# Two moves in the order of work of a two-layer cross-attention kernel: a text-context product on TensorE, a low-half subtraction on VectorE

### Which function is being tuned?

```python
text_probs = softmax(einsum('bqc,bkc->bqk', q, k_text) * scale)
q_sem = einsum('bqk,bkc->bqc', text_probs, text)
sem = einsum('bqc,bnc->bqn', q_sem, ip) * scale
fused = scores + SEM_SCALE * sem[:, None, :, :]
ip_probs = softmax(fused) * spatial_mask[None, None, :, None]
ip_out = einsum('bhqk,bhkd->bhqd', ip_probs, ip_v_h)
out = (text_out + IP_SCALE * ip_out) @ Wout + bout + residual
```

### Which lines change?

TensorE runs `text_ip(i + 1)` in window g = 3 behind `score_tile(u, 5)`, directly ahead of the first K matmuls, and no longer behind the last V tile; VectorE's read of that product moves with it, to a place behind `v_unit(n, 1)` and ahead of `maxima(n, 0)`. In window g = 4 VectorE runs `semantic_low(i + 1)` behind `maxima(n, 1)`, ahead of `k_unit(k, 0)` and `maxima(n, 2)`, and no longer ahead of `prob_low(u, 4)`. ScalarE, GpSimd, the transfers and all operations stay as they are.

```diff
--- before.py
+++ after.py
@@ -753,13 +753,13 @@
                     v_tile(n, 5)
                 elif l == 0:
                     out_tile(l, 0, 4)
-                if ahead and g == 3:
-                    text_ip(i + 1)
                 if ahead and g == 4:
                     turn_semantic(i + 1)
                 score_tile(u, 4)
                 weigh(u, 2)
                 score_tile(u, 5)
+                if ahead and g == 3:
+                    text_ip(i + 1)
                 if not more:
                     weigh(u, 3), weigh(u, 4), weigh(u, 5)
                     if l:
@@ -1702,12 +1702,8 @@
                     v_unit(n, 0)
                 else:
                     out_tile(l, 0, 2)
-                if ahead and g == 3:
-                    text_ip(i + 1)
                 add_semantic(u, 4)
                 add_semantic(u, 5)
-                if ahead and g == 4:
-                    semantic_low(i + 1)
                 low()
                 prob_low(u, 4)
                 if more:
@@ -1716,10 +1712,14 @@
                     out_tile(l, 0, 3)
                     if l == 0:
                         out_tile(l, 0, 4)
+                if ahead and g == 3:
+                    text_ip(i + 1)
                 if more:
                     maxima(n, 0)
                     context_work(1)
                     maxima(n, 1)
+                    if ahead and g == 4:
+                        semantic_low(i + 1)
                     if more2:
                         k_unit(k, 0)
                     else:
```

### What did one profiled run look like?

How to read it: one execution, slowest core, us unless ns; L and a number is a source line. 1 busy time by engine, 2 the same in 40 slices (tenths; PEclk the granted TensorE clock), 3 DMA queues, 4 the chain that set the end, 5 groups by cost and what they waited for, 6 DMA issues and landing times.

```text
span 1928.3 us, 53974 instructions
## 1 busy us (share of the span) xinstructions
PE 1833.7 (95%) x23163; PEld 1463.6 (76%) x23163; DVE 1164.6 (60%) x2904; ACT 781.8 (41%) x1569; POOL 430.7 (22%) x522
## 2 busy tenths in 40 slices
PE   7889999999999999998978999999999999999998
PEld 4567888888888788884556788878787877878874
DVE  5776666767676767546442556566565656565653
ACT  3243454455454545442221334344343433343441
POOL 3132342423242424221000112121121112121120
PEclk9999999999999999999999999999999999999999
DMA  5753344343344343443084122323131413232221
GB/s 242 150 169 84 117 136 123 124 129 116 111 127 120 105 143 97 132 146 136 13 153 140 26 54 83 91 69 106 48 106 41 126 48 104 58 112 55 82 54 43
DMA packets 122311, 198.49 MB, mean 103 GB/s; under 512 B 40424, under 2 KB 109432, under 8 KB 115480
## 3 DMA queue, kind: packets, MB, share of 16 engines
q1 hardware_dynamic: 116600, 164.50, 30.6%
q10 hardware_dynamic: 5472, 30.54, 4.4%
HBM read 133.91 MB, written 60.88 MB: 101 GB/s over the span
## 4 chain that ended last, share of the span: by engine, by line
PE 77%; DVE 8%; DMA 7%; ACT 4%; issue 2%; POOL 2%; SPq 0%; ACTq 0%; POOLq 0%; DVEq 0%
PE proj L510 50%; PE pv L658 5%; PE proj L477 5%; PE rows L611 4%; PE st L634 3%; PE rows L510 3%; DMA k_dram<-arena 3%; DMA arena<-k_dram 2%; PE st L642 2%; PE rows L612 2%; ACT arena L1005 1%; DMA cbuf<-w_dram 1%; DVE wparts L1344 1%; PE rows L620 1%; DVE w_hl L1366 1%
## 5 line engine op out<-in xcount | busy, mean ns | idle before, releaser
L510 PE MATMUL proj<-w_hl,cbuf 128*128 128x128 f16 x9600 | 602.0, 219 | 0.7 <-issue 0.7
L510 PE MATMUL proj<-cbuf,w_hl 128*128 128x322 f16 (+1 forms) x3840 | 595.1, 301 | 5.0 <-DVE arena L1507 2.6
L510 PEld LDWEIGHTS proj<-w_hl,cbuf 128*128 128x128 f16 x9600 | 549.2, 98 | 7.8 <-issue 1.3
L510 PEld LDWEIGHTS proj<-cbuf,w_hl 128*128 128x128 f16 x3840 | 369.7, 97 | 171.8 <-DVE arena L1507 2.9
L1257 POOL TENSOR_TENSOR arena<-arena 128x400 f16<-128x400 f32 x240 | 235.1, 979 | 937.3 <-ACT arena L1005 937.3
L1004 ACT ACTIVATE arena<-st,rs 128x400 f16<-128x400 f32 x480 | 287.0, 598 | 373.6 <-PE st L642 159.5
L1005 ACT ACTIVATE arena<-st,rs 128x400 f32<-128x400 f32 x480 | 285.6, 595 | 0.0
L980 ACT ACTIVATE arena<-proj 128x323 f16<-128x323 f32 (+1 forms) x160 | 70.5, 442 | 502.7 <-PE proj L510 489.0
L1552 DVE TENSOR_TENSOR arena<-arena 128x400 f16<-128x400 f32 x240 | 146.2, 609 | 139.7 <-ACT arena L1005 132.0
L658 PEld LDWEIGHTS pv<-arena 128*128 128x128 f16 x4480 | 184.6, 97 | 48.2 <-POOL arena L1257 13.2
L658 PE MATMUL pv<-arena 128*128 128x66 f16 (+1 forms) x4480 | 199.0, 185 | 11.7 <-POOL arena L1257 8.2
(11 more groups left out here) (166 smaller groups left out, 1793.8 us busy)
## 6 DMA issues: line engine op xcount, KB each, us to landing
arena<-k_dram SPq DMA_DIRECT2D x240, 185.2 KB, 3.6
k_dram<-arena SPq DMA_DIRECT2D x80, 322.5 KB, 2.9
c_dram<-cbuf SPq DMA_DIRECT2D x16, 1290.0 KB, 6.9
raw<-ctx_dram SPq DMA_DIRECT2D x14, 1290.0 KB, 7.7
cbuf<-c_dram SPq DMA_DIRECT2D x12, 1290.0 KB
cbuf<-w_dram ACTq DMA_DIRECT2D x24, 640.0 KB, 6.7
arena<-q_dram SPq DMA_DIRECT2D x48, 125.0 KB, 2.6
cbuf<-c_dram ACTq DMA_DIRECT2D x2, 2580.0 KB
```

Of the source, the lines that this page charges most:

```text
L510: mm = nc.tensor.matmul(out, x[a](k), w[b](k), start=(k == 0 and m == 0), stop=(k == KT - 1 and m == 2))
```

### How fast was the old version?

| | before |
|---|---|
| median of 3 runs | 1921.87 us (1921.6 to 1924.43) |
| profiled execution | 1930.09 us, span 1928.3 us |
| TensorE (PE) busy | 1833.7 us, 95% |
| TensorE weight loads (PEld) busy | 1463.6 us, 76% |
| VectorE (DVE) busy | 1164.6 us, 60% |
| ScalarE (ACT) busy | 781.8 us, 41% |
| GpSimd (POOL) busy | 430.7 us, 22% |
| granted TensorE clock | 0.991 of full speed |

### Faster or slower?

New time over old: 0.9957, so close to no change.

The changed kernel takes 1917.61 us, the median of 14 runs (1914.25 to 1920.73); the kernel before took 1924.28 us on the same chips, the median of 14 (1921.6 to 1933.23). The ratio is 0.9957 with a 95% interval of [0.9948, 0.9966]: faster by 0.43%, which of 1924.28 us is 8.3 us (6.5 to 10.0). The profiled execution took 1919.51 us, its span 1917.7 us, the granted TensorE clock 0.992.

What follows compares the result with a forecast made beforehand. The prediction took TensorE, busy for 95% of the span, as the bound, so only its idle time could be won. From 1921.9 us it took 6.3 and 0.4 us, giving 1915.2 us, range 1911.5 to 1918.8 us.

Steps and rivals of the forecast that it cites:

- The low half's gain: In g = 4 windows, TensorE's 1.3 us wait for the first maximum falls by 0.9 us each, 6.3 us in all.
- should delay nothing: In g = 4 windows, the 0.90 us operation behind the second maximum lies under twelve K matmuls and a weighing.
- The product's half: In g = 3 windows, 2.5 us of wait ahead of the product goes, 2.1 us is new; net 0.4 us.
- neither was what TensorE waited for there: In g = 3 windows, ScalarE and VectorE, idle for 7 us under the product before, did not hold up TensorE.
- The rival: Product's read wholly exposed, 0.94 us seven times; low half delays third maximum: about 1928.5 us; slower by over 0.2%, chance 0.03.

### Why the prediction came out near, and where a step missed

**The main cause, shown.** The kernel became faster, 1917.61 us for 1924.28 us, because VectorE no longer makes the low half of the semantic term ahead of the first maximum, for which TensorE waits. With that move alone the last of the five windows (g = 4) of each of the seven batches that prepare such a term fell from 22.17 to 21.15 us, TensorE's wait for the maxima from 9.3 to 2.1 us in all, and the kernel ran at 0.9975 [0.9961, 0.9989] of the time before. Of the 8.7 us that the whole change takes from the windows that it edits, 7.1 us come with this move alone.

**The low half's gain, "I take 0.9 us of each, 6.3 us in all": held, a little low.** It was 1.02 us, 7.1 us in seven windows. The prediction took VectorE's queue to be shortened by the operation's 0.90 us and by part of the 0.85 us of idle time ahead of it, and it said why the whole 1.33 us would not come back: the V half behind it waits for ScalarE. The runs size the parts. With the low half cut to 32 columns at its old place, the window fell by 0.64 us, exactly as much as the operation's slot in VectorE's queue, from its start to the start of the next instruction (0.81 to 0.17 us). By that rule the move wins the whole slot, 0.81 us, and the other 0.21 us out of the idle time ahead of it. Of the 1.33 us TensorE still waits 0.31 us. In the trace VectorE then waits 0.42 us for ScalarE's high half of V, which stands behind ScalarE's 0.83 us for the semantic high half; no run moved that one, so this last link is read from the trace and not shown by a run.

**That the low half, behind the second maximum, "should delay nothing": held for TensorE.** With the low half cut to 32 columns at the new place, the windows stayed at 21.15 or 21.16 us. TensorE has twelve K matmuls and a weighing there, 1.8 and 0.4 us. VectorE's next duties do move: K's low half starts 0.17 us later against the third maximum scores than with the short operation, and the third maximum ends 0.21 us before TensorE's next scores and not 0.28 us. That slack, not an absence of delay, is what makes the place free.

**The product's half, "about zero, 0.4 us": this step missed, by size and by a wait left out.** Moving the product of the text tokens with the ip tokens later gives 0.22 us in each of seven g = 3 windows, 1.5 us; with the product alone moved these windows took 25.69 us for 25.91. The sum had two terms, 0.36 us of wait removed and about 0.3 us of new wait for VectorE's read of the product.

Both are too small, by nearly the same amount. The first was taken from listed idle time, and start to start it is 0.53 us. The second was worked out from the read's 0.94 us against 0.82 us of K matmuls, which differ by 0.12 us only; about 0.2 us of the 0.3 has no source there. In the trace the read starts 0.21 us behind the first K matmul, lasts 0.95 us, and the maximum scores start 0.14 us behind its end: 1.30 us for 0.82, so 0.48 us of new wait, of which the profile lists 0.30.

What was left out is 0.17 us, a wait in the kernel before that the profile does not list. Behind the product VectorE had its read, a score addition, low probabilities and V's low half to do before the first maximum, so that maximum ended at 1779.66 us and held the second scores to 1779.72 us. With the product later, all but its read are done under it, and the second scores start 1.78 us behind the first for 1.95 us. The prediction said of ScalarE and VectorE that "neither was what TensorE waited for there"; for VectorE that was wrong. The sum is 0.53 - 0.48 + 0.17 = 0.22 us.

**The rival, that the new place of the low half and the product's read give everything back,** did not come. TensorE never waited for the third maximum, and of the read's 0.94 us it lost 0.48 us each time (0.30 us of it listed), since six K matmuls cover the rest. The rival's 1928.5 us also left out the 2.5 us won ahead of the product; with them it is 1926.0 us.

**The time.** The forecast was 1915.2 us from a base of 1921.87 us, a gain of 6.7 us. Measured were 1917.61 us beside 1924.28 us: 6.7 us by the medians, 8.3 us (6.5 to 10.0) by the ratio, and 8.7 us by the windows. That the medians give the forecast's own 6.7 us is luck: by the windows the forecast lacks 1.1 us of the product's half and 0.8 us of the low half's. The absolute time is 2.4 us above the forecast, as the base is in the same comparison. The times alone cannot tell the product's move from nothing (ratio 1.0003, [0.9989, 1.0016]); only the windows do.

### What carries over to other kernels?

When TensorE waits for another engine's small result, list what stands in that engine's queue ahead of it, and move behind it whatever is not needed until later: count the operation's slot, start to start, and look for the next releaser, which caps the gain. Where one tile is handed back and forth, ask also whether a long product before the hand-over leaves a backlog on the reader; work of the reader that can run under the product should get its inputs before it. Compare start to start: a matmul's modelled end hid a real wait of 0.17 us here.

### What did the runs show of the hardware?

**A copy on GpSimd took more than twice as long beside a VectorE operation.** At its new place the low half (L1634) runs beside GpSimd's own work, among it a copy (L1250). One view of each line in the kernel after, with the shortest, median and longest in ns:

```profile
L1634 DVE SCALAR_TENSOR_TENSOR raw<-raw,ss,sem_hi x8: 886/1060/1065, 1072.2 to 1793.9; 100x645 f16<-100x645 f32 x8
```

```profile
L1250 POOL CAST arena<-arena x80: 287/292/703, 156.9 to 1852.8; 128x128 f16<-128x128 f32 x80
```

The copy that overlaps the low half took 0.70 us where its median is 0.29 us; in the kernel before its longest was 0.293 us. With the low half cut to 32 columns at the same place, the copy no longer overlaps it and takes 0.29 us:

```profile
1790.38 0.29 POOL L1250 CAST arena<-arena 128x128 f16<-128x128 f32 x1
```

The Trainium skill, "GPSIMD Engine Reference", section "1. Specifications", says that GpSimd shares its SBUF interfaces with VectorE and contends with VectorE instructions that have two SBUF inputs. The low half has two (the term and its high half), and the traces agree for the copy, 0.70 us beside the low half and 0.29 us without it.

The low half itself also grew at its new place, by a fifth: 0.89 us (median of eight) before, 1.06 us after. The copy is not the reason. Cut to 32 columns the operation took 0.25 us at the old place and 0.42 us at the new one, the same 0.17 us more, with no copy beside it. Two things remain that both lengths share there: another GpSimd operation of 1.25 us, already running, and the second maximum's last instruction, with which the low half starts. No run separates them. Neither growth was on TensorE's path.

**A short operation is not short in proportion.** The low half cut from 645 to 32 columns, a twentieth, still took 0.25 us at the old place for 0.90 us. The Trainium skill, "VectorE: DVE Perf Modes", section "The TRN2 errata", states that operations from SBUF pay a fixed extra latency per instruction. The trace agrees in kind: from the two lengths one can estimate 0.22 us that do not depend on the columns (0.64 us for 613 columns, so 0.03 us for 32). In VectorE's queue, though, the short one held back the next instruction by 0.17 us only and the long one by 0.81 us, and these, not the listed durations, are what the window followed.
